# Layer norm scales move to ScalarE, and residual sums and the softplus's compensation to accumulating transfers

### Which function is being tuned?

```python
# mixer: xr = LN_C(x), rows of (batch, n) over time
xp, z = split(xr @ W_in.T)                      # 2 x 512 channels
u  = silu(causal_depthwise_conv(xp, 4 taps) + b_conv)
dt_raw, Bm, Cm = split(u @ W_xproj.T)           # 16, 16, 16
dt = softplus(dt_raw @ W_dt.T + b_dt)
h  = h * exp(dt * A) + dt * B * u               # scan over t, 16 states
y  = (sum_s h * C + u * D_param) * silu(z)
x  = x + (LN_O(y @ W_out.T) * gamma + beta)
# experts on t = x
w  = softmax(mean_over_batch(LN_T(t)) @ Wr + br)        # 8 experts
h1 = relu(bn1(LN_T(t) @ W1[e] + b1)); h2 = relu(bn2(h1 @ W2[e] + b2))
t  = t + sum_e w[e] * (h2 @ Wo[e] + bo[e])
```

### What was edited?

The layer norms' scale and bias are computed on ScalarE, as Ln and then Exp with scale -0.5, in place of GpSimd's power; the mean and the variance are no longer scaled by 1/16. The sum of the residual and beta, and that of the normalised output, are accumulating transfers in place of GpSimd adds. The softplus's compensation, 1 + w + e, was one VectorE instruction; now ScalarE writes 1 + w into scratch (the free t_t and x_in), two transfers sum it into dt, and e follows in the transfer that carried the whole before. As x_in is scratch in slots 7 to 10, x's load moves from slot 2 to slot 11. The layer norms' unused outputs of LN_T go to o_n.

```diff
-                    if s == 2 and project and not (isinstance(k, int) and k == NG - 2):
+                    if s == 11 and project and not (isinstance(k, int) and k == NG - 2):
                         sp.wait_ge(xt_ps, 2 * (k + 2))
+                        sp.wait_ge(one_added, 32 * (p + 1))
                         sp.dma_start(tiled(x_in), x_rows(xv, k + 2)).then_inc(x_loaded, 16)
...
+            def scale_and_bias(idx, g):
+                act.wait_ge(ln_spread[idx], g + 1)
+                act.activation(ln_tmp[:, idx, :], ln_var[:, idx, :], ACT.Ln, scale=1.0 / DM,
+                               bias=consts[:, idx, 0:1]).then_inc(ln_step[idx], 1)
+                act.wait_ge(ln_step[idx], 2 * g + 1)
+                act.activation(ln_scale[:, idx, :], ln_tmp[:, idx, :], ACT.Exp, scale=-0.5).then_inc(ln_step[idx], 1)
+                act.wait_ge(ln_step[idx], 2 * g + 2)
+                for tile in range(TILES):
+                    ins = act.activation(ln_bias[:, idx, tile:tile + 1], ln_mean[:, idx, tile:tile + 1], ACT.Identity,
+                                         scale=ln_scale[:, idx, tile:tile + 1])
+                ins.then_inc(ln_affine[idx], 1)
...
                     if mix and s == 11:
+                        if project:
+                            act.wait_ge(one_added, 32 * (p + 1))
                         copy_tt(0)
...
-                        act.activation(w2, e2, ACT.Identity, scale=-1.0, bias=consts[:, 5, 0:1]).then_inc(w_ready, 1)
+                        act.activation(w2, e2, ACT.Identity, scale=-1.0, bias=consts[:, 3, 0:1]).then_inc(w_ready, 1)
+                        act.wait_ge(w_ready, 2 * p + n + 1)
+                        act.activation(one_plus(par, n), w2, ACT.Identity,
+                                       bias=consts[:, 4, 0:1]).then_inc(one_ready, 1)
...
-                def compensate():
-                    dve.wait_ge(w_ready, 2 * (p + 1))
-                    dve.scalar_tensor_tensor(out=tmp[:, :, :], in0=log[:, :, :], scalar=1.0, in1=tmp[:, :, :],
-                                             op0=ALU.add, op1=ALU.add).then_inc(comp_ready, 1)
...
-            def scale_and_bias(idx, g):
-                pool.wait_ge(ln_spread[idx], g + 1)
-                pool.tensor_tensor(ln_tmp[:, idx, 0, :], ln_var[:, idx, :], consts[:, 1 + idx, :], ALU.add)
-                pool.tensor_tensor(ln_tmp[:, idx, 1, :], ln_mean[:, idx, :], consts[:, 4, :],
-                                   ALU.mult).then_inc(ln_step[idx], 1)
-                pool.wait_ge(ln_step[idx], 2 * g + 1)
-                pool.tensor_tensor(ln_scale[:, idx, :], ln_tmp[:, idx, 0, :], consts[:, 0, :],
-                                   ALU.pow).then_inc(ln_step[idx], 1)
-                pool.wait_ge(ln_step[idx], 2 * g + 2)
-                pool.tensor_tensor(ln_bias[:, idx, :], ln_tmp[:, idx, 1, :], ln_scale[:, idx, :],
-                                   ALU.mult).then_inc(ln_affine[idx], 1)
...
                     if mix and s == 4:
                         pool.wait_ge(res_loaded, 16 * (f + 1))
-                        pool.tensor_tensor(t_acc[1 - par][:, :, :], t_acc[1 - par][:, :, :], beta,
-                                           ALU.add).then_inc(affine, 1)
+                        pool.dma_start(t_acc[1 - par][:, :, :], beta, accum_op=ALU.add).then_inc(beta_added, 16)
...
-                    if mix and s == 8:
-                        pool.wait_ge(affine, 2 * f + 2)
-                        pool.tensor_tensor(t_acc[1 - par][:, :, :], t_acc[1 - par][:, :, :], o_n[:, :, :],
-                                           ALU.add).then_inc(t_ready, 1)
                     r = dt[1 - par][:, :, :]
+                    if project and s in (8, 9):
+                        pool.wait_ge(one_ready, 2 * p + s - 7)
+                        pool.dma_start(dt[1 - par][:, two(s - 8), :], one_plus(par, s - 8),
+                                       accum_op=ALU.add).then_inc(one_added, 16)
                     if project and s == 10:
-                        pool.wait_ge(comp_ready, p + 1)
-                        pool.dma_start(r, yacc[1 - par][:, :, :], accum_op=ALU.add).then_inc(comp_added, 16)
+                        pool.wait_ge(one_added, 32 * (p + 1))
+                        pool.dma_start(r, yacc[1 - par][:, :, :], accum_op=ALU.add).then_inc(e_added, 16)
...
                     if scan:
                         product(k, s, 0)
                         add(k, yacc[par], s, 0)
-                    if mix and s == 9:
-                        scale_and_bias(LN_T, f)
+                    if mix and s == 7:
+                        pool.wait_ge(affine, f + 1)
+                        pool.wait_ge(beta_added, 16 * (f + 1))
+                        pool.dma_start(t_acc[1 - par][:, :, :], o_n[:, :, :],
+                                       accum_op=ALU.add).then_inc(t_ready, 16)
```

More of the change, by code:

```diff
@@ L28 @@
 NE = 8
-ROOT_DM = DM ** 0.5
 KC, DC = DM // P, DI // P
@@ L82, in build @@
         bn = sb("bn", [P, 2, 2, NE, KC])
-        consts = sb("consts", [P, 6, TILES])
+        consts = sb("consts", [P, 5, TILES])
         half_bn = sb("half_bn", [P, NE * KC])
@@ L104, in build @@
         ln_var = sb("ln_var", [P, 3, TILES])
-        ln_tmp = sb("ln_tmp", [P, 3, 2, TILES])
+        ln_tmp = sb("ln_tmp", [P, 3, TILES])
         ln_scale = sb("ln_scale", [P, 3, TILES])
@@ L140, in build @@
         xd_ps, hi_ready, rows_ready = map(sem, ["xd_ps", "hi_ready", "rows_ready"])
-        dt_ps, relu_done, e_ready, w_ready, ln_ready, comp_ready, comp_added, dt_ready = map(
-            sem, ["dt_ps", "relu_done", "e_ready", "w_ready", "ln_ready", "comp_ready", "comp_added",
-                  "dt_ready"])
+        dt_ps, relu_done, e_ready, w_ready, one_ready, one_added, ln_ready, e_added, dt_ready = map(
+            sem, ["dt_ps", "relu_done", "e_ready", "w_ready", "one_ready", "one_added",
+                  "ln_ready", "e_added", "dt_ready"])
         skip_ready, dtu_ready, z_ps, zs_ready = map(sem, ["skip_ready", "dtu_ready", "z_ps", "zs_ready"])
-        gated, op_ps, o_copied, affine, t_ready, tt_ps, tt_ready, lg_ps, lg_step, sm_exp, w_done = map(
-            sem, ["gated", "op_ps", "o_copied", "affine", "t_ready", "tt_ps", "tt_ready", "lg_ps", "lg_step", "sm_exp", "w_done"])
+        gated, op_ps, o_copied, beta_added, affine, t_ready, tt_ps, tt_ready, lg_ps, lg_step, sm_exp, w_done = map(
+            sem, ["gated", "op_ps", "o_copied", "beta_added", "affine", "t_ready", "tt_ps", "tt_ready", "lg_ps", "lg_step", "sm_exp", "w_done"])
         ln_summed[1] = o_copied
@@ L164, in tiled, with one_plus @@
             return a[:, :, :].rearrange("p (b n) d -> p b (n d)", b=NB)
+        def one_plus(par, half):
+            return (t_t[1 - par][:, :, :], x_in[:, :, :].rearrange("p (c h) d -> p c (h d)", c=2))[half]
         def two(half):
@@ L223, in body @@
                         if not first(k, 2):
-                            sp.wait_ge(t_ready, f)
+                            sp.wait_ge(t_ready, 16 * f)
                         if not first(k, 3):
@@ L477, in centre_and_spread @@
                 act.activation(ln_mean[:, idx, :], ln_sum[:, idx, :], ACT.Identity,
-                               scale=-1.0 / (DM * ROOT_DM)).then_inc(ln_centre[idx], 1)
+                               scale=-1.0 / DM).then_inc(ln_centre[idx], 1)
                 act.wait_ge(ln_centre[idx], g + 1)
                 for tile in range(TILES):
-                    ins = act.activation(by_tile(unused)[:, tile, :], tiles[:, tile, :], ACT.Square,
-                                         scale=1.0 / ROOT_DM, bias=ln_mean[:, idx, tile:tile + 1],
+                    ins = act.activation(unused[:, tile, :], tiles[:, tile, :], ACT.Square,
+                                         bias=ln_mean[:, idx, tile:tile + 1],
                                          accum_out=ln_var[:, idx, tile:tile + 1])
                 ins.then_inc(ln_spread[idx], 1)
+            def scale_and_bias(idx, g):
[9 more added lines that the diff above has]
+                ins.then_inc(ln_affine[idx], 1)
             def by_tile(a):
@@ L490, in statistics @@
                 for tile in range(TILES):
-                    act.activation(by_tile(unused)[:, tile, :], tiles[:, tile, :], ACT.Identity,
+                    act.activation(unused[:, tile, :], tiles[:, tile, :], ACT.Identity,
                                    accum_out=ln_sum[:, idx, tile:tile + 1]).then_inc(ln_summed[idx], 1)
@@ L579, in body @@
                     if mix and s == 9:
-                        act.wait_ge(t_ready, f + 1)
-                        statistics(LN_T, f, t_acc[1 - par], t_t[1 - par])
+                        act.wait_ge(t_ready, 16 * (f + 1))
+                        statistics(LN_T, f, t_acc[1 - par], o_n)
+                        scale_and_bias(LN_T, f)
                     decays(s, 1)
@@ L611, in body @@
                     if mix and s == 5:
```

(54 more changed lines are left out.)

### What does the profiler show before the change?

How to read it: one execution, slowest core, us unless ns; L and a number is a source line. 1 busy time by engine, 2 the same in 40 slices (tenths; PEclk the granted TensorE clock), 3 DMA queues, 4 the chain that set the end, 5 groups by cost and what they waited for, 6 DMA issues and landing times.

```text
span 4945.0 us, 45551 instructions
## 1 busy us (share of the span) xinstructions
PE 4125.9 (83%) x13184; PEld 2397.2 (48%) x13184; DVE 4477.6 (91%) x5290; ACT 3561.6 (72%) x6434; POOL 3992.4 (81%) x2681
## 2 busy tenths in 40 slices
PE   3358888888888888888888888888888888888899
PEld 1125455455555455555455545455545545555555
DVE  4989999999999999999999999999999999999951
ACT  4667777777777777777787777788777777777653
POOL 3888888888888888888888888888888888888860
PEclk7669999999999999999999999999999999999999
DMA  4887778778778878778878778878777877777850
GB/s 137 177 170 166 161 170 176 167 165 170 162 166 176 173 161 173 165 163 172 175 162 173 164 160 174 175 167 171 163 162 170 178 168 166 165 161 164 174 111 9
DMA packets 262507, 801.34 MB, mean 162 GB/s; under 512 B 31264, under 2 KB 31536, under 8 KB 253552
## 3 DMA queue, kind: packets, MB, share of 16 engines
q0 software_dynamic: 156672, 604.05, 62.1%
q1 hardware_dynamic: 105584, 194.39, 13.4%
HBM read 176.52 MB, written 17.83 MB: 39 GB/s over the span
## 4 chain that ended last, share of the span: by engine, by line
DVE 26%; POOL 23%; issue 16%; ACT 12%; DMA 12%; PE 11%; SPq 0%; POOLq 0%; DVEq 0%; ACTq 0%
POOL hbuf L834 15%; DMA yacc<-hbuf 12%; DVE hbuf L712 11%; DVE dbu_ps L702 6%; DVE dtu L688 4%; PE f_ps L257 4%; ACT da L470 3%; POOL yacc L844 3%; PE r_ps L310 2%; PE r_ps L299 2%; DVE t_acc L670 2%; ACT dtu L590 2%; DVE dtu L751 2%; PE f_ps L291 1%; POOL o_n L867 1%
## 5 line engine op out<-in xcount | busy, mean ns | idle before, releaser
L834 POOL TENSOR_TENSOR hbuf<-hbuf,c_s 128x1024 f32<-128x1024 f32 x1024 | 2724.9, 2661 | 26.2 <-DVE hbuf L712 25.6
L712 DVE TENSOR_TENSOR_SCAN hbuf<-da,dbu_ps 128x512 f32<-128x512 f32 x2048 | 2377.6, 1201 | 181.8 <-DMA yacc<-hbuf 173.7
L470 ACT ACTIVATE da<-dt,vec 128x508 f32<-128x508 f32 x2048 | 1347.2, 708 | 22.2 <-DVE hbuf L712 21.3
L844 POOL DMA_DIRECT2D yacc<-hbuf x1024 | 907.0, 886 | 555.2 <-POOL hbuf L834 281.8
L257 PE MATMUL f_ps<-t_t,w_s 128*128 128x512 f32 x2048 | 1088.6, 667 | 297.3 <-DVE t_acc L670 273.4
L702 DVE TENSOR_TENSOR dbu_ps<-dtu,b_ps 128x512 f32<-128x512 f32 x2048 | 1315.6, 681 | 2.7 <-PE b_ps L252 0.7
L510 ACT ACTIVATE h<-f_ps,bn 128x512 f32<-128x512 f32 x1024 | 784.6, 769 | 678.5 <-PE f_ps L257 675.6
L291 PE MATMUL f_ps<-wo_s,h 128*128 128x256 f32 x4096 | 1041.8, 383 | 0.9 <-ACT h L510 0.9
L257 PE MATMUL f_ps<-h,w_s 128*128 128x512 f32 x2048 | 937.8, 595 | 27.9 <-DVE t_acc L670 27.1
L291 PEld LDWEIGHTS f_ps<-wo_s,h 128*128 128x128 f32 x4096 | 744.5, 192 | 195.8 <-issue 114.6
L257 PEld LDWEIGHTS f_ps<-t_t,w_s 128*128 128x128 f32 x2048 | 412.0, 208 | 809.4 <-issue 406.0
(11 more groups left out here) (87 smaller groups left out, 3390.3 us busy)
## 6 DMA issues: line engine op xcount, KB each, us to landing
yacc<-hbuf POOLq DMA_DIRECT2D x1024, 512.0 KB, 5.7
c_s<-c_hbm SPq DMA_DIRECT2D x512, 256.0 KB, 3.6
dt<-yacc POOLq DMA_DIRECT2D x32, 1024.0 KB, 10.0
dt<-zs POOLq DMA_DIRECT2D x32, 1024.0 KB, 10.1
x_in<-in_x SPq DMA_DIRECT2D x32, 512.0 KB, 6.0
t_acc<-in_x SPq DMA_DIRECT2D x32, 512.0 KB, 6.2
out_y<-t_acc SPq DMA_DIRECT2D x32, 512.0 KB, 5.8
w_s<-in_w SPq DMA_DIRECT2D x2, 2048.0 KB, 9.8
```

The source lines that it names most:

```text
L470: ins = act.activation(by_time(da[s % 2][:, d, :], 1), by_time(dt[par][:, d, :], 1), ACT.Exp, scale=a_neg[:, d, s:s + 1])
L712: dve.tensor_tensor_scan(hbuf[s % 2][:, c, :], da[s % 2][:, c, :], dbu_ps[:, c % 2, :], 0.0, ALU.mult, ALU.add).then_inc(scan_done, 1)
L834: pool.tensor_tensor(h, h, c, ALU.mult).then_inc(hp_done, 1)
L844: pool.dma_start(y, h, accum_op=ALU.add).then_inc(y_moved[half], 16)
```

### What were the times without the change?

| | before |
|---|---|
| time, median of 3 | 4947.89 us |
| the profiled execution's own time | 4947.23 us |
| its span | 4945.0 us |
| VectorE (DVE) busy | 4477.6 us, 91% |
| TensorE (PE) busy | 4125.9 us, 83% |
| GpSimd (POOL) busy | 3992.4 us, 81% |
| ScalarE (ACT) busy | 3561.6 us, 72% |
| software queue of transfers | 604.05 MB, 62.1% of 16 engines' span |
| hardware queues of transfers | 194.39 MB, 13.4% |
| accumulating transfer yacc<-hbuf, 512 KB | 1024 issues, 5.7 us from issue to landing |
| accumulating transfers dt<-yacc and dt<-zs, 1024 KB | 32 issues each, 10.0 and 10.1 us |
| mean granted TensorE clock | 0.94 |

### Faster or slower?

Run time went up by 0.98%.

The changed kernel took 4995.49 us, the median of 4 runs (4994.69 to 4998.17), against 4947.85 us for the kernel before beside it: 1.0098 times as long, 95% interval 1.0082 to 1.0114, 48 us more. The forecast was 63 us less.

What follows compares the result with a forecast made beforehand. The prediction took VectorE to set the pace, with the engines around it nearly full, and summed 4948 - 123 - 30 + 50 + 40 = 4885 us, with a range of 4810 to 4970 us.

Steps and rivals of the forecast that it cites:

- VectorE sets the pace; all of it lies in the stream of scans, so it counts fully at first.: VectorE, busy 91% of the span, loses the compensation, 3.85 us a group over 32 groups: 123 us less.
- GpSimd is not the limit.: GpSimd loses two adds and three chains, 11.6 us a group, but this was not taken to set the pace.
- It issues the hbuf transfers sooner, 30 us.: GpSimd, with less backlog, issues the hbuf transfers sooner, trimming the scans' waits by perhaps 1 us a group: 30 us less.
- Four transfers of 10.7 us a group, 50 us.: Four added half-megabyte accumulating transfers, about 10.7 us a group together, ahead of a nearly full stretch: 1.5 us a group, 50 us more.
- Two passes of 1.15 us and three chains of 1.3 us, 40 us.: ScalarE's added work, where slots 8 to 10 are 97 to 100% busy: waits for decays, 1.3 us a group, 40 us more.
- The strongest way to the other side: ScalarE's added 4 us delays slots 5 to 10; extra transfers lengthen scans' waits: about 4990 us; slower by over 0.2%: 0.26.

### Why was the prediction wrong?

**The main cause.** Work was taken from an engine that did not set the pace where it stood, and what replaced it went to engines that did. VectorE was the busiest engine (91%), but with its 3.9 us instruction, the softplus's compensation, left out and nothing put in its place, the kernel gained 14 us, 0.29%, not 123 us. What replaces it costs far more. Step by step on the otherwise unchanged kernel, two accumulating transfers into dt cost 63 us, x's load moved to slot 11 27 us, and ScalarE's two passes 22 us, together 97 us slower than before. The layer norms' scales on ScalarE cost 21 us alone; the residual sums by transfers gain 15 us alone. In the whole change these overlap to 48 us. There GpSimd is relieved and slots 9 to 13 are even 1.8 us a group shorter than before, but ScalarE, with the scales, makes slot 7 1.5 us and slots 15 and 0 1.3 us longer.

**"VectorE sets the pace; all of it lies in the stream of scans, so it counts fully at first."** The sum counted 123 us for the instruction removed. This is the step that failed, and it decides the direction. The row that it rested on said something else: the scans idled 181.8 us, 173.7 of them behind the transfers that free hbuf. An engine that waits for its buffers is fed by the chain that frees them, here GpSimd's product, its issue and the landing. With the instruction left out the scans' wait for those transfers rose from 173.7 to 259.4 us while VectorE's busy time fell by 113 us. GpSimd took 13.5 us (13.7 without the instruction) from its issue of dt<-yacc to the transfer into yacc that it holds up.

**"GpSimd is not the limit."** This step failed too. From the residual add to its issue of dt<-yacc, about 19 us, GpSimd idled 1.4 us, and its time for issuing transfers stood nowhere in the sum. The four added issues keep it busy about 4.7 us a group, so its busy time fell by 7.3 us a group and not by 11.6.

**"It issues the hbuf transfers sooner, 30 us."** The mechanism was right. In the change the scans' wait for transfers fell from 173.7 to 138.5 us, and with only the scales moved off GpSimd to 55.4 us. But other waits took its place: for TensorE's results 181.7 to 295.0 us in the change.

**"Four transfers of 10.7 us a group, 50 us."** The term priced bytes in the queue. With the compensation left out and its two transfers into dt added, the kernel took 63 us more and GpSimd's busy time grew by 64 us. By the traces the pair costs its issues, 1.8 us a group in a stretch where GpSimd idles only 1.4 us, and 6 us once ahead of the first scans. Only for x's load, which GpSimd does not issue, do the runs show the crowding that the term stood for: in slot 11 it costs 27 us, and lands in 9.9 us instead of 6.0. The residual's pair replaces two GpSimd adds of 2.65 us by issues of 1.17 and 1.50 us, and is part of a change that gains 15 us. For the compensation's transfers and x's load alone the term should have been some 90 us.

**"Two passes of 1.15 us and three chains of 1.3 us, 40 us."** The durations hold: 1.15 us and 1.35 us. The passes cost 22 us. The scales cost 21 us alone, but that is net of what GpSimd's relief gives, which the sum had in another term; by slots they add 3.0 us a group and take 1.7 us off. So the term was too small. Its place was only partly right as well: the sum looked at slots 8 to 10, from three windows of 10 us in which ScalarE was busy 97 to 100%, while the two windows between them showed it busy 8.20 and 4.59 of 10 us:

```profile
2070.00:2080.00 10.00, 6.54 (x24) 3.94 (x22) 9.27 (x7) 8.20 (x26) 9.25 (x9) 1.00 0.80 159
...
2090.00:2100.00 10.00, 9.85 (x44) 6.70 (x45) 8.47 (x11) 4.59 (x9) 7.05 (x6) 1.00 0.98 205
```

With the scales alone on ScalarE slot 7 grew from 8.42 to 9.90 us, as VectorE waits there for ScalarE's copy of the projected rows and for the decays. The first weighing of the next group waits 1.12 us: TensorE's weight loads wait 124.6 us for ScalarE's gates, 57.6 us before, and the new chain in slot 13 stands ahead of the gates of slots 14 and 15. The end of the chain of waits moved with it: ScalarE's share is 12% before, 46% with the scales alone and 45% in the change.

**The strongest way to the other side** was priced at 4990 us, 5 us from the measurement. Its first mechanism, ScalarE's added work on the path, is at work. Its second, longer waits of the scans for transfers, is not in the change, where they fell; it shows where the scales stay on GpSimd (256.5 us with the compensation's part alone, against 173.7). So the closeness of 4990 is partly luck. It is luck too that the forecast's sum with the measured 14 us in place of 123 gives 4994 us: the transfers' term was too small, and the overlap of the parts was not in it.

**What stays open.** The parts alone add up to about 103 us and measure 48 us together. The traces fit a reason: the compensation's part costs GpSimd's time (busy 4031.3 us with it alone), and the other two parts give GpSimd time (3759.6 us in the change). Without the two transfers into dt the change took 4986.5 us, no measurable gain, and GpSimd's products waited 422.0 us for VectorE's scans, where they waited 27.4 us in the kernel on which the same transfers cost 63 us. No run takes time off GpSimd in the change and leaves all else alone. Nor does one leave the compensation out with the scales and residual sums changed, so whether VectorE's saving is worth more once GpSimd has room is not known.

### What carries over to other kernels?

Before work is taken off the busiest engine, look at what ends its idle time in the very slots where the work stands: if it waits there for buffers that others free, the saving turns into more waiting. A run with the instruction simply left out prices the best case for the kernel as it is; here it was 0.3%. An accumulating transfer also costs the engine that issues it: where GpSimd had almost no idle time, two issues a group cost 63 us, and where it had, nothing measurable. And a share of busy time read from a few windows says little of those between.

### What did the runs show of the hardware?

- A ScalarE instruction on 128x1 elements takes 283 ns, and four back to back 0.85 us; a layer norm's scale and bias for four tiles cost 1.35 us of ScalarE (with Ln and Exp on 128x4, 297 and 206 ns), against some 2.1 us of GpSimd for the same by a power of 128x4 (1.04 us) and three small products and sums.
- VectorE's tiny operation wgt<-lg,sm on 128x16 elements, with both inputs in SBUF, took 1482 ns in the mean before, but 285 ns with the residual sums alone off GpSimd, while one of the same width that reads PSUM and one SBUF row (lg<-r_ps,row) took 148 ns. The Trainium skill, page "SBUF — State Buffer", section "SBUF: two separate sides", calls the port pair of VectorE and GpSimd an exclusive lock, taken by a VectorE operation with two SBUF inputs against a GpSimd operation that reads SBUF. The traces agree: in the kernel before, 31 of the 32 ran beside a GpSimd instruction and ended, in the median, 0.03 us after it, and the one that did not took 174 ns. So what such an operation costs hangs on where in GpSimd's stream it falls, and not on the residual sums as such: in the change, where they are off GpSimd too, it took 732 ns.

```profile
L744 DVE TENSOR_TENSOR wgt<-lg,sm 128x16 f32<-128x16 f32 x32 | 47.4, 1482 | 1.1
```

```profile
L748 DVE TENSOR_TENSOR wgt<-lg,sm 128x16 f32<-128x16 f32 x32 | 9.1, 285 | 1.1
```

The first is the kernel before, the second the one with the residual sums alone by transfers.

- An accumulating transfer within SBUF took 5.7 us from issue to landing for 512 KB and 10.0 us for 1024 KB. By the fit for transfers issued from GpSimd in the Trainium skill, page "DMA: Bandwidth & Descriptors", section "Anatomy of one DMA — SWDGE (gpsimd) path", an estimate is 3.2 us for 512 KB. The measurement decides for this kernel: from 512 to 1024 KB the landing takes 4.3 us more, in a queue that is seldom empty.
- GpSimd's issue of a transfer keeps it busy 0.87 us for hbuf's halves, 1.17 us for o_n and 1.50 us for beta, which is repeated over the four tiles in its access pattern. In a stretch where GpSimd was otherwise idle for 1.4 us in 18, two more issues lengthened the stretch by 1.8 us.
